# Layer 3's weight made in one VectorE operation from the raw mask, with the minus-coefficient term moved to the bias

## What was changed

ScalarE's sign operations and their PSUM banks go. VectorE makes each chunk of m3 as coeff_two * mask + (W3 + I), from two SBUF operands. The term -coeff times the sum of a token's features is the same for all outputs of the token: ScalarE copies x3 into a spare PSUM bank with the scale -coeff and lets the accumulator leave the sum in one column of x3_neg, and the output add takes this column as a scalar beside the bias. The place of the m3 chunks in VectorE's order stays; the sums stand at the end of ScalarE's turn.

```diff
-            def signs(b, chunks):
-
-                act.wait_ge(mask_ld[b % 2], 16 * (b // 2 + 1))
-                for c in chunks:
-                    before(act, m3_ok, C * b + c - 1)
-                    nc.scalar.activation(sign_bank(c), mask_raw[b % 2][:, c], ACT.Identity,
-                                         scale=coeff_two[:, b:b + 1], bias=coeff_neg[:, b:b + 1]).then_inc(cs_ok, 1)
+            def x3_sum(b):
+
+                act.wait_ge(x_ok[3], b + 1)
+                act.wait_ge(coeff_ok, 2)
+                act.wait_ge(unit_hi, W3 + C)
+                before(act, x3_neg_ok, b)
+                nc.scalar.activation(flat(ps_wt[0]), x_n[3][:], ACT.Copy, scale=coeff_neg[:, b:b + 1],
+                                     accum_out=x3_neg[:, b:b + 1]).then_inc(x3_neg_ok, 1)
...
             def x3_out(b):
                 dve.wait_ge(mm[2], b + 1)
+                before(dve, x3_neg_ok, b)
...
-            def m3_add(b, chunks):
+            def m3_make(b, chunks):
+                dve.wait_ge(mask_ld[b % 2], 16 * (b // 2 + 1))
                 before(dve, mm[3], b - 1)
                 for c in chunks:
-                    dve.wait_ge(cs_ok, C * b + c + 1)
-                    nc.vector.tensor_tensor(m3[b % 2][:, c], sign_bank(c), w3_t[:, c], ALU.add).then_inc(m3_ok, 1)
+                    nc.vector.scalar_tensor_tensor(m3[b % 2][:, c], mask_raw[b % 2][:, c], coeff_two[:, b:b + 1], w3_t[:, c],
+                                                   ALU.mult, ALU.add).then_inc(m3_ok, 1)
 
             def y_out(b):
                 dve.wait_ge(mm[3], b + 1)
+                dve.wait_ge(x3_neg_ok, b + 1)
                 before(dve, y_st[b % 2], 16 * (b // 2))
-                nc.vector.tensor_tensor(y_n[b % 2][:], layer3_bank(b), bias3[:], ALU.add).then_inc(y_ok, 1)
+                nc.vector.scalar_tensor_tensor(y_n[b % 2][:], layer3_bank(b), x3_neg[:, b:b + 1], bias3[:],
+                                               ALU.add, ALU.add).then_inc(y_ok, 1)
```

More of the change, by code:

```diff
@@ L43, in adapter_chain @@
         coeff_neg = sb("coeff_neg", [P, NB])
+        x3_neg = sb("x3_neg", [P, NB])
         bias0 = sb("bias0", [1, D])
@@ L147, in adapter_chain @@
         row_lo = sem("row_lo")
-        cs_ok = sem("cs_ok")
+        x3_neg_ok = sem("x3_neg_ok")
         m3_ok = sem("m3_ok")
@@ L171, in unit_bank @@
             return [ps_wt[0][:], ps_wt[1][:], ps_wt[2][:], ps_31[:].rearrange("p (c o) -> p c o", c=C)][n % C]
-        def sign_bank(c):
-            return flat(ps_wt[(0, 2)[c % 2]])
         def layer0_bank(b):
@@ L282, in load_mask @@
                 else:
-                    before(sp, cs_ok, C * (b - 1))
+                    before(sp, m3_ok, C * (b - 1))
                 sp.dma_start(mask_raw[b % 2], mask[b].rearrange("(p c) o -> p c o", c=C)).then_inc(mask_ld[b % 2], 16)
@@ L494, in _ @@
             nc.scalar.activation(coeff_neg[:], coeff_all[:], ACT.Copy, scale=-1.0).then_inc(coeff_ok, 1)
-            act.wait_ge(coeff_ok, 2)
             units_round(w3_t, W3, range(0, C // 2))
@@ L499, in _ @@
             units_round(w3_t, W3, range(C // 2, C))
-            act.wait_ge(unit_hi, W3 + C)
-            signs(0, [0])
             w2_round(1, 1)
-            signs(0, [1])
             x1_out(2)
-            signs(0, [2])
             x_round(2, 1)
-            signs(0, [3])
+            x3_sum(0)
             w1_round(2, 0)
@@ L514, in _ @@
                     row_round(t - 1, 3)
-                signs(t - 2, [0])
                 b_round(t)
-                signs(t - 2, [1])
                 x_round(1, t - 1)
-                signs(t - 2, [2, 3])
                 w2_round(t - 1, 0)
@@ L530, in _ @@
                 row_round(t, 2)
-            signs(LAST - 1, [0, 1])
+                x3_sum(t - 2)
             x_round(1, LAST)
-            signs(LAST - 1, [2, 3])
             w2_round(LAST, 0)
@@ L536, in _ @@
             x3_copy(LAST - 1)
-            signs(LAST, [0, 1])
+            x3_sum(LAST - 1)
             x_round(2, LAST)
-            signs(LAST, [2, 3])
             x3_copy(LAST)
+            x3_sum(LAST)
         @block.vector
@@ L648, in _ @@
             w2_turn(1, range(C // 2, C))
+            dve.wait_ge(coeff_ok, 2)
             dve.wait_ge(unit_hi, W3 + C)
-            m3_add(0, [0, 1, 2])
+            m3_make(0, [0, 1, 2])
             w1_turn(2, range(0, C // 2))
-            m3_add(0, [3])
+            m3_make(0, [3])
             dve.wait_ge(bias3_ld, 16)
@@ L665, in _ @@
                 w2_turn(t - 1, range(0, C // 2))
-                m3_add(t - 2, [0])
+                m3_make(t - 2, [0])
                 y_out(t - 3)
@@ L669, in _ @@
                 w2_turn(t - 1, range(C // 2, C))
-                m3_add(t - 2, [1])
+                m3_make(t - 2, [1])
                 x3_out(t - 2)
                 w1_turn(t, range(0, C // 2))
-                m3_add(t - 2, [2])
+                m3_make(t - 2, [2])
                 x2_out(t - 1)
@@ L678, in _ @@
                 row_rest(t, 1)
-                m3_add(t - 2, [3])
+                m3_make(t - 2, [3])
             x_rest(2, LAST - 1)
             w2_turn(LAST, range(0, C // 2))
-            m3_add(LAST - 1, [0])
+            m3_make(LAST - 1, [0])
             y_out(LAST - 2)
@@ L685, in _ @@
             w2_turn(LAST, range(C // 2, C))
-            m3_add(LAST - 1, [1])
+            m3_make(LAST - 1, [1])
             x3_out(LAST - 1)
-            m3_add(LAST - 1, [2, 3])
+            m3_make(LAST - 1, [2, 3])
             x2_out(LAST)
             w_rest(w2_lo, w2_t, w2_hi, LAST, w2_hi_ok, w2_lo_ok, 1)
-            m3_add(LAST, [0, 1])
+            m3_make(LAST, [0, 1])
             x_rest(2, LAST)
-            m3_add(LAST, [2, 3])
+            m3_make(LAST, [2, 3])
             x3_out(LAST)
             y_out(LAST - 1)
+            dve.wait_ge(x3_neg_ok, NB)
             dve.wait_ge(y_st[LAST % 2], 16 * (LAST // 2))
@@ L698, in _ @@
                 dve.wait_ge(mm[3], NB + h)
-                nc.vector.tensor_tensor(y_n[LAST % 2][:, a:e], layer3_bank(LAST, h)[:, a:e], bias3[:, a:e],
-                                        ALU.add).then_inc(y_ok, 1)
+                nc.vector.scalar_tensor_tensor(y_n[LAST % 2][:, a:e], layer3_bank(LAST, h)[:, a:e], x3_neg[:, LAST:NB],
+                                               bias3[:, a:e], ALU.add, ALU.add).then_inc(y_ok, 1)
         @block.tensor
```

## What the kernel has to compute

```python
x = x + (x @ base_weight.T + base_bias + lora(x, ids_lora))   # layer 0
x = x + x @ w1[ids_w1].T                                      # layer 1, per batch
x = x + x @ w2[ids_w2].T                                      # layer 2, per batch
sign = 2 * mask - 1                                           # [8, 512, 512], mask is int32
x = x + (x @ W3.T + b3) + (x @ sign) * coeff[:, None, None]   # layer 3
```

## Where the time went without the edit

| what | before |
|---|---|
| median of 3 runs | 159.54 us (159.12 to 160.62) |
| the profiled execution | 159.92 us, span 157.8 us |
| TensorE (PE) busy | 141.7 us, 90% |
| VectorE (DVE) busy | 106.8 us, 68% |
| ScalarE (ACT) busy | 95.4 us, 60% |
| GpSimd (POOL) busy | 71.1 us, 45% |
| TensorE idle, 60 to 142 us | 1.9 us, ended by VectorE's w_lo L572 |
| VectorE busy, 80 to 100 us | 15.12 of 20.00 us |
| granted TensorE clock, 59.90 to 63.40 us | 0.53 |
| share of the chain that ended last | PE 71%, DVE 12%, ACT 5% |

### Its profile

The page is one execution under the profiler, slowest core; times in us unless marked ns, Lnnn a source line. Parts: engine busy times, 40 slices in busy tenths (PEclk is TensorE's granted clock), DMA queues, the critical chain, the costliest instruction groups (busy, mean ns, idle before and its releaser), DMA issues.

```text
span 157.8 us, 2442 instructions
## 1 busy us (share of the span) xinstructions
PE 141.7 (90%) x700; PEld 107.1 (68%) x700; DVE 106.8 (68%) x176; ACT 95.4 (60%) x148; POOL 71.1 (45%) x48
## 2 busy tenths in 40 slices
PE   6599999999968829999997999999979999998893
PEld 6478868777832617857886588668965887684571
DVE  0460675699568599669646998597478994898721
ACT  3453855475496677667837757975566488557310
POOL 5423030085353943994380308980910369705000
PEclk9955999999999995999999999999999999999999
DMA  5888699999969999999999999999999981010011
GB/s 167 256 256 276 218 193 261 240 256 303 181 231 224 185 186 214 219 372 297 188 313 172 252 199 284 386 225 232 255 219 246 276 299 69 17 49 0 0 69 68
DMA packets 34035, 32.94 MB, mean 209 GB/s; under 512 B 2214, under 2 KB 27814, under 8 KB 32998
## 3 DMA queue, kind: packets, MB, share of 16 engines
q1 hardware_dynamic: 33808, 32.51, 87.3%
q0 software_dynamic: 144, 0.27, 0.8%
q10 hardware_dynamic: 70, 0.00, 0.0%
HBM read 30.68 MB, written 2.10 MB: 208 GB/s over the span
## 4 chain that ended last, share of the span: by engine, by line
PE 71%; DVE 12%; ACT 5%; issue 5%; DMA 3%; POOL 2%; SPq 1%; ACTq 0%; DVEq 0%; POOLq 0%
PE ps L850 12%; PE ps L780 12%; PE ps L773 8%; PE ps L774 8%; PE ps L775 8%; PE ps_xt L735 7%; DMA base_raw<-_L_cond_base_weight_dram 3%; PE ps_wt L719 2%; DVE x_lo L552 2%; DVE w_t L561 2%; PE ps_wt L729 2%; PE ps_lora L788 2%; DVE w_lo L581 2%; DVE m L611 2%; PE ps_lora L787 2%
## 5 line engine op out<-in xcount | busy, mean ns | idle before, releaser
L356 POOL TENSOR_TENSOR w_lo<-w_t,w_hi 128x1024 fp32r<-128x1024 f32 x22 | 52.0, 2387 | 33.1 <-ACT w_hi L418 33.0
L850 PE MATMUL ps<-m,x_t 128*128 128x512 f32 x56 | 26.9, 605 | 2.6 <-DVE m L611 2.1
L368 POOL TENSOR_TENSOR b_stack<-b_t,b_stack 32x512 fp32r<-32x512 f32 x8 | 12.4, 1556 | 35.1 <-ACT b_stack L442 35.1
L552 DVE TENSOR_TENSOR x_lo<-ps_xt,x_hi 128x512 fp32r<-128x512 f32 x24 | 16.3, 688 | 17.2 <-ACT x_hi L407 17.1
L418 ACT ACTIVATE w_hi<-w_t 128x1024 fp32r<-128x1024 f32 x24 | 24.3, 1047 | 3.5 <-DVE w_t L561 3.5
L611 DVE TENSOR_TENSOR m<-ps_wt,w_t 128x512 f32<-128x512 f32 x32 | 21.1, 666 | 2.0 <-ACT ps_wt L459 1.9
L561 DVE STREAM_TRANSPOSE w_t<-w_own 128x512 f32<-128x512 f32 x32 | 20.5, 678 | 0.0
L735 PEld LDWEIGHTS ps_xt<-ident,x_n 128*128 128x128 f32 x128 | 16.3, 161 | 6.0 <-issue 3.9
L735 PE MATMUL ps_xt<-ident,x_n 128*128 128x128 f32 x128 | 20.2, 285 | 0.1
L850 PEld LDWEIGHTS ps<-m,x_t 128*128 128x128 f32 x56 | 9.7, 190 | 12.9 <-issue 8.3
L407 ACT ACTIVATE x_hi<-ps_xt 128x512 fp32r<-128x512 f32 x24 | 14.1, 596 | 5.6 <-PE ps_xt L735 5.4
(11 more groups left out here) (100 smaller groups left out, 242.7 us busy)
## 6 DMA issues: line engine op xcount, KB each, us to landing
w_own<-in_L_cond_weight_dram SPq DMA_DIRECT2D x48, 256.0 KB, 7.8
base_raw<-in_L_cond_weight_dram SPq DMA_DIRECT2D x16, 256.0 KB, 9.3
mask_own<-in_mask_Bx4096x_ik_dram SPq DMA_DIRECT2D x4, 1024.0 KB, 9.8
w_raw<-in_mask_Bx4096x_ik_dram SPq DMA_DIRECT2D x4, 1024.0 KB, 8.3
x_n<-in_x_dram SPq DMA_DIRECT2D x8, 256.0 KB, 8.1
out_dram<-y_n SPq DMA_DIRECT2D x7, 256.0 KB, 8.8
base_raw<-_L_cond_base_weight_dram SPq DMA_DIRECT2D x4, 256.0 KB, 5.0
w_raw<-in_L_cond_W_dram SPq DMA_DIRECT2D x4, 256.0 KB, 6.1
```

The costliest lines, as they stand in the source:

```text
L356: nc.gpsimd.tensor_tensor(lo[:, a:e], t_[:, a:e], hi[:, a:e].bitcast(F32), ALU.subtract).then_inc(lo_ok, 1)
L552: nc.vector.tensor_tensor(xl(l, b)[:], xt_bank(l)[:], xh(l, b)[:].bitcast(F32), ALU.subtract).then_inc(x_lo_ok[l], 1)
L850: last = nc.tensor.matmul(layer3_bank(b), x3_t[b % 2][:, c], m3[b % 2][:, c], start=(c == 0), stop=(c == C - 1))
```

## Measured

Change in run time: +0.85%.

| what | before | after |
|---|---|---|
| median, 20 runs of each | 159.33 us | 160.98 us |
| ratio after to before | 1 | 1.0085 (95% interval 1.0056 to 1.0114) |
| ScalarE busy in the profiled execution | 95.4 us | 79.2 us |
| VectorE busy | 106.8 us | 118.3 us |
| GpSimd busy | 71.1 us | 77.1 us |

The change made the kernel slower by 0.85%, about 1.4 us; this ratio compares runs of the fast state alone, while the medians hold all 20 runs of each. The profiled execution of after took 159.08 us and is the fastest of its 20, and the span of its trace (156.9 us) is even shorter than that of before (157.8 us). Spans of single executions therefore don't tell the two apart: the profiled one of before ran at the lower TensorE clock early on (slices 3 and 4 of the clock row) and that of after did not, and none of the changed work has begun there.

The account below looks back on a forecast made before the run. TensorE was taken to bound the middle (60 to 142 us), so time could move only around 42 to 60 us and in the tail. Terms: -1.5 early, -0.6 tail, +0.8 blocked chunks, sum -1.3 us, giving 158.2 us, range 155.3 to 162.0.

Parts of the forecast that it names:

- 1.5 us won early: Around 42 to 60 us, where TensorE waits for x_lo and m: half of the possible 1.5 and 1.7 us.
- 0.8 us lost to blocked chunks: Middle of the kernel: chunks held up by GpSimd cost TensorE, after slack, perhaps 0.8 us.
- Three chunks back to back would save about 1.5 us: Early: holds if the third chunk slips in ahead of GpSimd's next subtraction.
- one of the two outcomes named: Early third chunk: either slips in ahead of GpSimd's next subtraction, or is blocked for most of a 2.4 us one.
- Part of the low clock spared, up to 1.7 us: Behind the early gap: a shorter gap may spare part of the low clock there, up to 1.7 us.
- The tail's 0.6 us: Tail: GpSimd's last subtraction starts earlier, VectorE's own is not held up, x_lo comes about 0.6 us sooner.
- The price of one chunk: VectorE's m3 chunks: 0.55 to 0.6 us without meeting a GpSimd operation, up to 2.4 us more when meeting one.
- the rival that was named: Third early chunk and about one per batch blocked, TensorE's gaps grow some 3 us, 162.5 us; slower by over 1%: 0.26.

## Review

### Why the prediction was wrong

The prediction was 158.2 us, 1.3 us faster, by three terms: 1.5 us won early (about half of 1.5 us from three chunks back to back and 1.7 us from a low clock spared), 0.6 us won in the tail, 0.8 us lost to blocked chunks. The kernel became 0.85% slower (interval 0.56 to 1.14%), about 1.4 us; the medians of 20 runs of each were 160.98 and 159.33 us. In one trace of each kernel the three terms measured 0.22 us lost early, 0.43 us won and 1.43 us lost in the tail, 1.22 us slower in all. The early gain did not come, and the blocked chunks cost more than was set down for them and in another place.

**The main cause.** The chunks of m3 (the four 128x512 parts in which VectorE makes layer 3's weight of a batch) now read two operands from SBUF, and where such a chunk meets one of GpSimd's SBUF subtractions, it waits for the subtraction to end. In the last batches three chunks stand directly in such a place: 2.01, 2.96 and 2.43 us long (the last is the first of a pair that took 3.10) instead of 0.71 undisturbed. VectorE works in a fixed order, so the residual adds behind them come late and TensorE waits 0.5 and 0.6 us for them. Alone, a blocked chunk in the place of the 2.96 us one cost nothing in two other kernels (2.54 us with ScalarE's signs written to SBUF in the kernel before, 2.65 us with unread signs put back after the change); with the 2.01 us chunk ahead of it, VectorE fell behind. From the end of layer 0 of the last batch to the last product the kernel took 23.71 us against 22.71 before. With the mask operand replaced by a PSUM one for the last three batches alone, this stretch took 22.28 us and the kernel was at 0.997 of before (0.993 to 1.002): that swap alone takes the loss away.

The Trainium skill, "SBUF — State Buffer", section "Who interferes with whom", says that a VectorE instruction with two SBUF inputs contends with a GpSimd instruction that reads SBUF, and that the port pair they share is an exclusive lock. The trace agrees: the 2.01 us chunk and the pair of 3.10 us lie across GpSimd subtractions, and with one operand from PSUM no chunk of the whole kernel took over 0.751 us. The 2.96 us chunk was held for longer than the subtraction it met: it came 0.10 us before the end of one and waited for the next one too.

**The part that the prediction left out.** It counted the freed ScalarE as free and named only an earlier start of GpSimd's last subtraction as a gain. But GpSimd's subtraction makes the low part of a weight from the high part that ScalarE writes, so it waits for ScalarE; and before the change ScalarE came to the high parts only behind its sign operations, the last of which waited 1.87 us for a chunk of VectorE. Without the signs GpSimd's series of four begins 0.94 us ahead of the chunk of 2.01 us, where it began 0.15 us behind that chunk before; its last subtraction begins 0.51 us ahead of the pair of 3.10 us, where it began 1.35 us behind it. With the signs put back on ScalarE as work that nobody reads, the chunk that took 2.01 us took 0.71, the pair of 3.10 us took 1.40, and the tail went from 23.71 to 22.89 us. With the signs written to SBUF in the kernel before, so that VectorE has the second SBUF operand but ScalarE is not freed, the tail stayed at 22.71 us. Shown in the traces of the tail, one of each kernel, is then that it takes both; the whole time of the kernel with the signs put back (1.003 of before, 0.996 to 1.010) is too uncertain to add to this.

**"Three chunks back to back would save about 1.5 us": this step failed.** The third early chunk began 0.05 us behind a GpSimd subtraction (43.65 against 43.60 us) and was blocked (three chunks in 4.14 us), which was one of the two outcomes named. But also with no chunk blocked nothing was won. With a PSUM operand in place of the mask in all batches TensorE came to the transposes of x1 of batch 2 6.51 us after the last transposes of W3, against 8.46 before, so the chunks did save their time; but its wait for x_lo (the low part of x1) behind them grew from 3.7 to 6.2 us, and the early stretch took 16.05 us against 15.52. VectorE was ready sooner and then waited 2.32 us for the layer 2 weight of batch 2 to land, which stands ahead of x_lo in its order. That load is issued behind the transposes of W3, which the change does not move. In the trace of before, the last quarter of the weight landed at 54.62 us, 0.5 us before VectorE took it up at 55.14; so about 0.5 us was there to win, not 1.5. And the landing varied by more than that from trace to trace: from the issue of the mask load just ahead of it to the landing, 11.2 us before, 11.5 after, 12.1 with the PSUM operand in all batches, 13.4 without the feature sums.

**"Part of the low clock spared, up to 1.7 us": not here.** The gap kept its length of 3.7 us, and in the stretch behind it the granted clock was 0.80 before and after. No run shows such a saving either. With ScalarE's signs written to SBUF in the kernel before the last gap was 1.6 us and the stretch behind it took 7.05 us at a clock of 1.00 instead of 8.68; but there the lower level had come earlier: from 45 to 55 us the granted clock was 0.66, against 1.00 before, and the early stretch took 16.62 us.

**The tail's 0.6 us: mechanism right, size near, and outweighed.** The prediction had GpSimd's last subtraction out of the way of VectorE's own one, and x_lo sooner. VectorE's own subtraction went from 1.80 to 1.21 us as GpSimd's came earlier. Without blocked chunks the tail is 0.43 us shorter than before; with them it is 1.00 us longer. The blocked chunks therefore cost 1.43 us, against the 0.8 us forecast, and not in the middle: there the stretch of 65.02 us stayed (64.98 us) although single chunks were blocked in it too, for up to 2.01 us, and with the PSUM operand in the last three batches alone it took 65.07 us with a chunk of 2.98 us in it. The loss was laid into the stretch with slack, and fell into the one without. The price of one chunk was near: 0.71 us free against 0.55 to 0.6 estimated, and up to 2.25 us more when blocked, against 2.4.

**The range and the rival.** By the ratio the change stayed within 1%, which had been given a chance of 0.32. 160.98 us lies in the range of 155.3 to 162.0 us, on the side of the rival that was named, blocked chunks making VectorE late. That rival priced 3 us, with VectorE late for h_stack or x_lo; measured were 1.4 us, and it came late for the residual adds of the tail. The added feature sums are no cause of the loss in the tail, and the kernel is no faster without them: without them and with the shorter output add the tail took 23.69 us, and the kernel 161.39 us.

The 0.22 us by which the early stretch grew lie in layer 3 of the first batch. With no sign to wait for, its first product came 0.56 us sooner (2.48 us after the last transposes of W3 instead of 3.04); from there to the transposes of x1 of batch 2 it took 0.73 us longer (6.15 instead of 5.42), with the blocked third chunk in between. From those to layer 1 of batch 2 it took 7.11 and 7.05 us. The landing of the layer 2 weight has no part in it: after the change it landed at 52.92 us, 0.35 us before VectorE took it up at 53.27.

### What to carry to other kernels

Before an operand moves from PSUM to SBUF, look at what GpSimd reads at that moment: price each VectorE instruction with two SBUF operands by the GpSimd instruction it may meet (here up to 2.96 us instead of 0.71), and count it where nothing behind it has slack. An engine that becomes free is not neutral: follow who waits for it, and see what its successors now run into. And before a gain is put on an engine's earlier finish, check when the transfer lands that comes next in its order.

### What the runs showed of the hardware that was not expected

The blocking goes one way and back: GpSimd's subtraction rose from 2387 to 2553 ns on average while VectorE's chunks rose from 666 to 976 and 1133 ns (723 ns in the new form with one PSUM operand). GpSimd's series of four did not hold VectorE for its whole 10.31 us: the longest chunk took 2.96 us. One by one, each from the timeline after, its subtractions are:

```profile
124.86 2.40 POOL L356 TENSOR_TENSOR w_lo<-w_t,w_hi 128x1024 fp32r<-128x1024 f32 x1 [2.63 <-ACT w_hi L418]
127.22 2.85 POOL L356 TENSOR_TENSOR w_lo<-w_t,w_hi 128x1024 fp32r<-128x1024 f32 x1
130.04 2.35 POOL L356 TENSOR_TENSOR w_lo<-w_t,w_hi 128x1024 fp32r<-128x1024 f32 x1
132.35 2.82 POOL L356 TENSOR_TENSOR w_lo<-w_t,w_hi 128x1024 fp32r<-128x1024 f32 x1
```

The chunk at 125.80 ended 0.55 us after the first, and the second took 2.85 us. The chunk at 129.97 began 0.10 us before the second ended, yet the third went first; the chunk ended 0.54 us after the third, and the fourth took 2.82 us. So VectorE got in between two subtractions, not always at the next end, and the subtraction behind it was about 0.45 us longer each time.

An int32 mask and a float32 tile, both from SBUF, with a per-partition scalar, took 0.705 us at the least, close to the 0.702 us of the same form with one PSUM operand: in these runs the second SBUF operand cost nothing until it met GpSimd.
